# A transformer block on one core: the attention projection moved behind the QKV products of the next step

## The diff under test

PE no longer does the projection of sequence t - 3 at the end of step t. It does it in step t + 1, behind the QKV products and ahead of the transposes of the next context by token. This holds for steps 4 to 31 (the sequences 0 to 27); the last four sequences keep the old place and the old bank. For sequences 0 to 27 the result goes to columns 256 to 399 of bank 0, beside y, and no more to bank 2. DVE multiplies by the gate behind the first maxima of the step and no more ahead of them. The waits follow the buffers: the projection waits for y to be read, the transposes of y three steps ahead wait for the gate to have read bank 0, and the transposes of the context wait for the copy of the one before in bank 2 and no more for the gate.

```diff
--- before.py
+++ after.py
@@ -175,6 +175,15 @@
         S_BANK = (3, 4)
         ST_BANK = (5, 6)
         B_MOD2 = 5
+        LATE = NB - 4
+        def projected(b):
+            return bank[B_TOK][:, 0:D] if isinstance(b, int) and b >= LATE else bank[B_XT][:, 256:256 + D]
         H_BANK = (3, 4, 7, 3, 4)
         H_FIRST = (3, 4, 3, 4, 3)
 
@@ -889,7 +898,7 @@
                 dve.wait_ge(s[f"bcg_in{p}"], 16 * (2 * i + u // 2) + 16)
                 if due(b - 1):
                     dve.wait_ge(s["x1_ready"], b - 1)
-                v.tensor_tensor(gated[p][:, :], bank[B_TOK][:, 0:D], bcg[p][:, :], ALU.mult)\
+                v.tensor_tensor(gated[p][:, :], projected(b), bcg[p][:, :], ALU.mult)\
                     .then_inc(s["gated_read"], 1)
 
             def statistics(i, u):
@@ -966,12 +975,14 @@
             def step(i, u, behind, more):
                 if has(2, behind, more) and behind > 0:
                     scale_y(*later(i, u, 2))
-                if has(-4, behind, more):
+                if has(-4, behind, more) and more < 0:
                     gate_attention(*later(i, u, -4))
                 if more == -1:
                     scale_y2(0, 0)
                 if has(0, behind, more):
                     maxima(i, u, 0)
+                if has(-4, behind, more) and more >= 0:
+                    gate_attention(*later(i, u, -4))
                 if has(-3, behind, more):
                     invert_sums(*later(i, u, -3))
                     divide(*later(i, u, -3))
@@ -1111,6 +1122,8 @@
                 pe.wait_ge(s["t_repeated"], b + 1)
                 if due(b):
                     pe.wait_ge(s["yT_ready"], b)
+                if due(b - 6):
+                    pe.wait_ge(s["gated_read"], b - 6)
                 transpose_y(bank[B_XT], tn[p]).then_inc(s["xT_done"], 1)
 
             def front_qkv(i, u):
@@ -1208,8 +1221,10 @@
             def context_by_token(i, u):
                 b, p = 4 * i + u, u % 2
                 pe.wait_ge(s["ctxT_ev"], b + 1)
-                if due(b):
+                if isinstance(b, int) and b > LATE:
                     pe.wait_ge(s["gated_read"], b)
+                elif due(b):
+                    pe.wait_ge(s["back_ev"], b)
                 else:
                     pe.wait_ge(s["shift_placed1"], 2)
                 for h in range(2):
@@ -1225,8 +1240,11 @@
             def project(i, u):
                 b, p = 4 * i + u, u % 2
                 pe.wait_ge(s["back_ev"], b + 1)
-                mmul(bank[B_TOK][:, 0:D], backT[:, 0, :], wp_a[:, :], start=True, stop=False)
-                mmul(bank[B_TOK][:, 0:D], backT[:, 1, :], wp_b[:, :], start=False, stop=True)\
+                if not isinstance(b, int) or b < LATE:
+                    pe.wait_ge(s["yT_ready"], min(b + 7, NB) if isinstance(b, int) else b + 7)
+                dst = projected(b)
+                mmul(dst, backT[:, 0, :], wp_a[:, :], start=True, stop=False)
+                mmul(dst, backT[:, 1, :], wp_b[:, :], start=False, stop=True)\
                     .then_inc(s["wp_done"], 1)
 
             front_x(0, 0)
@@ -1256,6 +1274,8 @@
                     transpose_m(*later(i, u, -1), 1)
                 if has(2, behind, more):
                     front_qkv(*later(i, u, 2))
+                if has(-4, behind, more) and more >= 0:
+                    project(*later(i, u, -4))
                 if has(-3, behind, more):
                     context_by_token(*later(i, u, -3))
                 if more == -3:
@@ -1285,7 +1305,7 @@
                     weigh(*later(i, u, -2), 1)
                 if more == -3:
                     contract(0, 0)
-                if has(-3, behind, more):
+                if has(-3, behind, more) and more <= 0:
                     project(*later(i, u, -3))
                 if more == -2:
                     expand(0, 0, (2, 3))
@@ -1306,6 +1326,7 @@
                     b = 2 * j + t
                     if isinstance(b, int) and b == 0:
 
+                        pe.wait_ge(s["gated_read"], LATE)
                         pe.wait_ge(s["yT_ready"], NB)
                         pe.wait_ge(s["v_ready"], NB)
                         pe.wait_ge(s["w1_split"], 1)
```

## What the kernel has to compute

```python
def _attn(x, Wq, Wk, Wv, Wp, bp):
    q, k, v = (heads(x @ W) for W in (Wq, Wk, Wv))
    scores = jnp.einsum('bhqd,bhkd->bhqk', q, k) / np.sqrt(HD)
    scores = jnp.where(mask, -jnp.inf, scores)
    w = jax.nn.softmax(scores, axis=-1)
    ctx = jnp.einsum('bhqk,bhkd->bhqd', w, v).transpose(0, 2, 1, 3).reshape(b, t, d)
    return ctx @ Wp + bp

x = x + g_msa[:, None, :] * _attn(_modulate(_ln(x), sh_msa, sc_msa), Wq, Wk, Wv, Wp, bp)
x = x + g_mlp[:, None, :] * _mlp(_modulate(_ln(x), sh_mlp, sc_mlp), W1, b1, W2, b2)
```

## The kernel as it stood

| | us |
|---|---|
| median of 3 runs | 303.14 |
| lowest, highest | 302.72, 304.22 |
| profiled execution, its own time | 303.26 |
| its span in the trace | 301.4 |
| PE busy | 281.7 (93%) |
| ACT busy | 226.3 (75%) |
| DVE busy | 219.2 (73%) |
| POOL busy | 198.4 (66%) |

### Profiler output for the unedited kernel

The page is one execution under the profiler, slowest core; times in us unless marked ns, Lnnn a source line. Parts: engine busy times, 40 slices in busy tenths (PEclk is TensorE's granted clock), DMA queues, the critical chain, the costliest instruction groups (busy, mean ns, idle before and its releaser), DMA issues.

```text
span 301.4 us, 11840 instructions
## 1 busy us (share of the span) xinstructions
PE 281.7 (93%) x3584; PEld 227.3 (75%) x3584; DVE 219.2 (73%) x632; ACT 226.3 (75%) x612; POOL 198.4 (66%) x492
## 2 busy tenths in 40 slices
PE   5898989999998999999999997988899999999995
PEld 3455557777776777777777775666799999999995
DVE  7789678898987988989888896886285535445340
ACT  5253578999998999999999995857757667575753
POOL 7434188999998999999999988876634232323222
PEclk9996599999999999999999997999999999999999
DMA  3995344757659456475665764631113223231323
GB/s 81 275 213 111 71 82 95 136 97 126 119 102 142 86 109 128 90 139 101 114 120 99 145 93 83 108 63 21 29 41 71 50 52 66 44 74 39 76 42 59
DMA packets 88243, 28.56 MB, mean 95 GB/s; under 512 B 70048, under 2 KB 87891, under 8 KB 88212
## 3 DMA queue, kind: packets, MB, share of 16 engines
q1 hardware_dynamic: 88212, 28.17, 49.3%
HBM read 8.73 MB, written 2.40 MB: 37 GB/s over the span
## 4 chain that ended last, share of the span: by engine, by line
PE 60%; DVE 11%; POOL 9%; issue 9%; ACT 6%; DMA 1%; POOLq 1%; SPq 1%; ACTq 0%; DVEq 0%
PE bank L1349 13%; PE bank L1203 6%; PE bank L1145 3%; PE bank L1332 3%; PE bank L1334 3%; PE bank L1333 3%; PE bank L1335 3%; POOL P L449 3%; PE bank L1184 3%; ACT stack L613 3%; PE bank L1228 3%; PE bank L1170 2%; PE bank L1123 2%; PE bank L1157 2%; ACT P L639 2%
## 5 line engine op out<-in xcount | busy, mean ns | idle before, releaser
L861 DVE TENSOR_REDUCE mx<-bank 128x4 f32<-128x512 f32 x128 | 82.1, 683 | 9.2 <-PE bank L1157 9.2
L639 ACT ACTIVATE P<-bank 128x512 f32<-128x512 f32 x128 | 72.5, 593 | 10.7 <-PE bank L1184 10.6
L449 POOL TENSOR_SCALAR_AFFINE_SELECT P<-P 128x512 f32<-128x512 f32 x128 | 78.6, 637 | 2.4 <-ACT P L639 2.3
L734 ACT ACTIVATE hT<-bank,b1c 128x256 f32<-128x256 f32 (+1 forms) x80 | 36.3, 474 | 26.8 <-PE bank L1335 26.8
L1349 PE MATMUL bank<-w,hT 128*128 128x144 f32 (+1 forms) x320 | 41.9, 286 | 0.0
L613 ACT CAST stack<-bank 128x432 bf16<-128x432 f32 x64 | 30.6, 532 | 15.0 <-PE bank L1129 14.7
L1349 PEld LDWEIGHTS bank<-w,hT 128*128 128x128 f32 (+1 forms) x320 | 40.2, 190 | 0.0
L412 POOL COPY tn<-tn 128x32 f32<-128x32 f32 x64 | 13.9, 219 | 35.8 <-DVE tn L822 33.0
L1203 PE MATMUL bank<-P,vx 128*20 128x128 f32 (+1 forms) x1024 | 34.3, 274 | 1.3 <-issue 0.3
L529 POOL TENSOR_TENSOR xr<-xr,gated 128x144 f32 (+1 forms) x32 | 15.8, 498 | 26.5 <-DVE gated L1015 26.0
L1203 PEld LDWEIGHTS bank<-P,vx 128*20 128x20 f32 (+1 forms) x1024 | 25.4, 95 | 7.7 <-issue 2.8
(11 more groups left out here) (160 smaller groups left out, 702.2 us busy)
## 6 DMA issues: line engine op xcount, KB each, us to landing
bcg<-gates SPq DMA_DIRECT2D x64, 72.0 KB, 2.9
out<-xr SPq DMA_DIRECT2D x15, 144.0 KB, 2.7
xr<-in_x SPq DMA_DIRECT2D x1, 1152.0 KB, 7.2
qkT<-mT SPq DMA_DIRECT2D x64, 4.0 KB
xr<-in_x SPq DMA_DIRECT2D x1, 576.0 KB, 4.8
w<-in_L_cond_W SPq DMA_DIRECT2D x2, 288.0 KB
qkT<-stack SPq DMA_TRANSPOSE x32, 4.3
xr<-in_x SPq DMA_DIRECT2D x1, 432.0 KB, 3.6
```

The costliest lines, as they stand in the source:

```text
L449: g.affine_select(out=part, in_=part, compare_op=ALU.is_ge, fill=0.0, base=0, pattern=[[0, HH // 2], [1, 128]], channel_multiplier=-1).the ...
L639: a.activation(P[p][h][:, n * HH // 2:(n + 1) * HH // 2, :], bank[ST_BANK[n]][:, :].rearrange("p (h t) -> p h t", t=128), ACT.Exp, scale=S ...
L734: a.activation(hT[q][0:n, c, :], bank[h_bank(j)[c]][0:n, 0:256], ACT.Silu, bias=b1c[0:n, c:c + 1]).then_inc(s["silu_done"], 1)
L861: v.tensor_reduce(mx[:, h, n * HH // 2:(n + 1) * HH // 2], bank[k][:, :].rearrange("p (h t) -> p h t", t=128), AX.X, ALU.max)\
```

## A guess before measuring

It took a loop of waits through PE and ACT to bound each attention step: 0.60 us delay less 0.14 and 0.16 leaves 0.3 us, over 28 steps 8.4 us, giving 311 us, range 302 to 316.

## On the chip

The edit cost 2.3% of the run time.

| | us |
|---|---|
| before, median (4 runs) | 303.41 |
| after, median (4 runs) | 310.06 (309.40 to 310.86) |
| ratio, 95% interval | 1.0228 (1.0197 to 1.0258) |
| span of the profiled execution, before and after | 301.4, 307.4 |

What follows compares the result with a forecast made beforehand.

Steps and rivals of the forecast that it cites:

- The old place would give nothing back: End of step: masks start up to 0.37 us earlier without the projection, but scores by key gain at most 0.14 us.
- The 0.14 us: Between ACT's exponentials ending (132.19) and the scores by key (132.33): the most that can be won there per step.
- The projection's price in the new place: Behind the QKV products on PE: 0.69 us of projection less 0.09 us of waiting delays the transpose about 0.60 us.
- PE's wait ahead of the transpose: On PE before the transpose of the maxima at 129.71: about 0.1 us of waiting, counted as 0.09.
- An allowance of 0.16 us: Estimated deduction per step for a projection perhaps cheaper in its new place and for ends that are modelled.
- The 28 steps: Attention steps that are changed: 0.3 us lost in each, 8.4 us in all.
- VectorE pushes the same way: On DVE between its two maxima: a new wait for the projection also slows the step; no size given.
- The other side: Copy finds slack in ACT, loop through the maxima binds: each step wins about 0.1 us, 300.3 us; chance of faster 0.15.

Runs made afterwards that it cites:

- the run that freed VectorE: Changed kernel with the projection put behind the transposes of the context by token on PE, and the gate behind the division on VectorE: 310.34 us, ratio 1.023.

## Looking back

### Why the prediction was right, and where its steps were not

**The main cause.** The kernel takes 2.3% longer because the projection was moved from a place where it cost nothing into the loop that sets the length of a step. It now stands on TensorE between the scores by key and the transpose of the row maxima; ScalarE, which works in order, waits for that transpose ahead of its copy, and with the copy the exponentials are late that release the next scores by key. ScalarE's idle time ahead of these copies went from 0.3 to 7.6 us over 24 steps, and these steps became 7.5 us longer. With the projection's products left out in the new place the kernel took 303.5 us against 303.0 of the kernel before, and 15 steps at the full clock took 79.59 us, against 79.73 in the kernel before and 84.74 in the changed one; with all work kept and only the copy put behind the next exponential it took 304.8 us instead of 310.1.

**The old place would give nothing back: right, and more than was said.** The prediction held that the masks could start 0.37 us earlier and the scores by key at most 0.14 us. With the projection left out in the old place alone the kernel took 303.9 us against 303.0 of its own comparison, and 24 steps took 128.50 us against 128.53. The 0.14 us was mis-sized: it lies between the end of the exponential and the scores by key in the kernel before, after and with the projection left out, which fits the time of the signal, and 0 was won.

**The projection's price in the new place: right in kind, its terms off in size.** It was taken as 0.69 us, from its start to the masks behind it; in the new place it takes 0.49 us (132.14 to 132.63). PE's wait ahead of the transpose, taken as 0.09 us, was 0.15 (the transpose starts 0.47 us behind the start of the products ahead of it, and 0.32 where it waits for nothing): the way from the scores by key to the transpose went from 2.70 us (127.01 to 129.71) to 3.04, by 0.34 where 0.49 were added. In the kernel before this wait was for GpSimd, which prepares the row maxima (done at 129.65); in the changed one GpSimd is done 0.40 us ahead of PE. An allowance of 0.16 us had been made for both, against 0.20 + 0.06 measured. This error and the credit of 0.14 us nearly cancel, so the 0.3 us a step that was forecast met 0.31 us measured over 24 steps, in part by luck.

**The 28 steps: a little too many.** 0.3 us for each of 28 steps gave 8.4 us and 311 us; measured are 310.06, 6.65 us above the kernel before. Over 24 steps the loss is 7.5 us, but the last four steps of the 28 are not like the others. Steps 29 to 31 together lost 0.16 us in the profiled executions (16.03 to 16.19 us). Step 28 became 1.27 us shorter there: the granted clock of PE was 0.80 in it before and 1.00 after. That belongs to the execution and is not shown to come from the change: the other three executions of the changed kernel had a lower mean clock (0.972 against 0.978) and took 0.4 to 1.5 us longer.

**VectorE pushes the same way: wrong.** The prediction counted VectorE's new wait for the projection between its maxima as a second push. With the gate moved behind the division, and the projection behind the transposes of the context, so that this wait went from 6.7 to 0.5 us, the kernel still took 310.3 us. VectorE had room.

**The other side.** It was that the copy finds slack in ScalarE's order, and that the loop through the maxima binds, with 0.1 us a step to be won. The copy found no slack: its wait of 7.6 us stands against 7.5 us by which the 24 steps grew. The way over the maxima did set the transpose in the kernel before, but PE was only 0.15 us shorter there, and 0.49 us were added to it.

The Trainium skill, "TensorE: Matmul & The Clock Gate", in its specification table, has ScalarE's queue as a strict FIFO. The traces agree: the exponential that reads other data started only behind the late copy (134.06, then 134.23), and exchanging the two brought 5.3 us. The Trainium skill, "Perfetto Trace Analysis", section "Identifying the Most-Contended Engine", judges VectorE, ScalarE and GpSimd by their busy share and TensorE by the share of its weight loads and by its share of the peak rate. By the busy shares ScalarE leads in the 24 steps of the kernel before, with 121.27 of 128.53 us (94%), against 89% for VectorE, 91% for GpSimd and 75% for the weight loads. That agrees with the loop found here, which runs through ScalarE, while TensorE, busy for 98%, could be relieved of the projection without a gain.

**What is left.** With the copy behind the exponential the changed kernel is still 0.5% above the kernel before (1.0006 to 1.0096), 5.41 against 5.36 us a step. What binds there was not tested.

### What to carry to other kernels

Where every engine is nearly full, a step is a loop of waits, and work is moved well only off the loop: ask of the old place whether the engine behind it waits for something else anyway, and of the new place which in-order engine waits for the next thing in that queue. A gap that has the same size in every kernel (0.14 us here) is more likely the time of a signal than slack; a wait that is large but not on the loop (VectorE's 6.7 us) can be taken away without a gain. An exchange that helps one order can hurt another: putting the copy behind the exponential won 5.3 us with the projection in the new place and cost 7.2 us with it in the old one, because the copy also releases the products with the values, behind which the projection then stands.

### What the runs showed of the hardware that was not expected

The same four matmul instructions of the projection took 0.69 us from their start to the next group where they stood between the products with the values and the masks, 0.49 us between the QKV products and the transposes of the context, and 0.59 us (132.49 to 133.08, same bank as in the 0.49) between these transposes and the scores by key, in the run that freed VectorE. So the price of a group differs with its neighbours; which part of a neighbour does it was not tested.

In step 28 PE waits for GpSimd, which there computes a power of 1.67 us between its other work. In the kernel before this wait was 2.21 us, and behind it the products ran slowly: between 183 and 186 us the mean granted clock was 0.52, close to the lower of the two levels (1.2 of 2.4 GHz). After, the wait was 1.81 us, and the clock stayed at 1.00. The window of the kernel before, then that of after:

```profile
183.00:186.00 3.00, 3.00 (x23) 2.37 (x24) 0.70 (x3) 1.21 (x3) 2.91 (x7) 0.52 0.30 60
```

```profile
189.00:192.00 3.00, 2.52 (x31) 2.20 (x31) 0.90 (x5) 1.21 (x3) 2.83 (x8) 1.00 0.49 92
```

In the kernel with VectorE freed the wait was 1.98 us, the clock fell in that step again (0.65 over the step), and the step took 9.74 us. So the step took 7.45 us where the clock stayed and 8.72 and 9.74 us where it fell. The length of the pause alone does not tell which it will be: in the kernel before with the projection left out it was 1.73 us, shorter than the 1.81 us above, and the clock fell (0.52 between 182 and 186 us).
